# Attention of two layers: 32-row scores, mask off the matrix engine, other PSUM lines, values in two halves

### What is the reference?

```python
def _L2_attn_ref(z, W_qkv):                     # no mask
    qkv = jnp.einsum('bnd,ed->bne', z, W_qkv)
    qkv = qkv.reshape(b, n, k, 3, Dh).transpose(3, 0, 2, 1, 4)
    q, kk, v = (qkv[0], qkv[1], qkv[2])
    scores = jnp.einsum('bhnd,bhmd->bhnm', q, kk) * scale
    A = jax.nn.softmax(scores, axis=-1)
    out = jnp.einsum('bhnm,bhmd->bhnd', A, v)

def _L3_attn_ref(x, Wk, Wq, Wv, Wu, kln_w, kln_b, qln_w, qln_b):
    k = _ln((x @ Wk.T).reshape(b, t, h, s), kln_w, kln_b)      # layer norm of each head
    q = _ln((x @ Wq.T).reshape(b, t, h, s), qln_w, qln_b)
    v = (x @ Wv.T).reshape(b, t, h, s)
    dot = jnp.einsum('bqhs,bkhs->bhqk', q, k) * scalefactor
    dot = jnp.where(causal, -jnp.inf, dot)                     # keys after the query
    attn = jax.nn.softmax(dot, axis=-1)
    out = jnp.einsum('bhqk,bkhs->bqhs', attn, v).reshape(b, t, e)
    return out @ Wu.T
```

### What was edited?

- `k_one`, its DMA copies and its zeroing are gone. A matmul for scores or maxima takes the 32 partitions of its head, out of `q_st`, `k_st` and `q_less`, and no others.
- The maxima are made for two heads at a time, in pairs of PSUM banks (`best`, two pairs). In layer 2 VectorE reduces a pair in one instruction; in layer 3 it takes each head with `tensor_tensor_reduce`, which adds the mask (`after_q`, now 512 wide in f32) and writes the sum back to PSUM.
- In layer 3 no matmul adds a mask. After the exponential GpSimd clears the future part of the diagonal tiles of four heads with one `affine_select` (`keep_past`), and the values follow two key tiles behind the scores (`LAG = 2`, 1 in layer 2).
- All jobs that ScalarE empties (exponentials, stacks, projections, splits) share one line of three banks (`score`). The transposed maxima and the transposed output go through one job of a `best` pair (`MO`).
- `values` is issued in two column halves, with maxima and a score matmul between them.
- In layer 3 the mean of each head is taken off the weights of q and k once (`w_mean`) rather than off q and k in every batch.

```diff
-    UNITS = T * H4
-    HALF = UNITS // 2
+    PAIRS = T * H4 // 2
+    HALF = PAIRS // 2
+    LAG = 2 if causal else 1
...
-        k_one = [sb(f"k_one{g}", [P, H4, N], F32R) for g in range(G)]
-        probs = [sb(f"probs{i}", [P, N]) for i in range(2 * H4)]
+        probs = [sb(f"probs{i}", [P, H4, N]) for i in range(T)]
...
-        bank = banks(8)
-        best = Ring(sem, "best", bank[0:2], UNITS)
-        score = Ring(sem, "score", bank[2:6], G * T * H4)
-        pv = bank[6]
-        misc = Misc(sem, "misc", bank[7], pv, lists, (("QS", 0), ("MT", 0), ("QS", 2)))
+        best_scores = ctx.enter_context(nc.psum_tensor(f"a{layer}_best_scores", [P, 4, N], F32))
+        bank = banks(4)
+        best = Line(sem, "best", [best_scores[:, 0:2, :], best_scores[:, 2:4, :]], dve_lists)
+        score = Line(sem, "score", bank[0:3], act_lists)
+        pv = bank[3]
...
-            def maximum(ub, ug, n):
-                last = pe.matmul(bank[:, 0:keys(qt)], q_st[ug][:, qt * P:(qt + 1) * P], k_one[ug][:, h, 0:keys(qt)],
-                                 start=True, stop=not causal)
+            def maximum(kind, b, ug, n, *name):
+                qt, h0, h1 = heads_of(n)
+                bank = best.open(pe, kind, b, *name)
+                for i, h in enumerate((h0, h1)):
+                    last = pe.matmul(bank[:, i, 0:keys(qt)], q_st[ug][32 * h:32 * h + 32, qt * P:(qt + 1) * P],
+                                     k_st[ug][32 * h:32 * h + 32, 0:keys(qt)], start=True, stop=True)
+                last.then_inc(best.full, 1)
...
-                if causal:
-                    last = pe.matmul(bank[:, qt * P:(qt + 1) * P], ident16[:, :], after_q[:, :], start=False, stop=True)
...
+            def scores(kind, b, g, kt, h):
+                bank = open_score(kind, b, "E", g, kt, h)
+                pe.matmul(bank[:, rows(kt)], k_st[g][32 * h:32 * h + 32, kt * P:(kt + 1) * P],
+                          q_less[g % 2][32 * h:32 * h + 32, rows(kt)], start=True, stop=True).then_inc(score.full, 1)
+
+            def values(kind, b, par, g, kt, half):
+                columns = halves(kt)[half]
+                if half == 0:
+                    if kt == 0:
+                        pe.wait_ge(pv_free, b * G + (g + 1))
+                    if causal:
+                        pe.wait_ge(past_only, (b * G + g) * T + (kt + 1))
+                    score.done(pe, kind, b, "E", g, kt, 3)
+                if columns is not None:
+                    for h in range(H4):
+                        last = pe.matmul(pv[32 * h:32 * h + 32, columns], vaug[par][:, kt, H4 * g + h, :],
+                                         probs[kt][:, h, columns], start=(kt == 0 and half == 0),
...
+                        scores(kind, b, g, kt, 0)
+                        if unit[0]:
+                            maximum(kind, b, *unit[0], "S", g, kt, 0)
...
+                        scores(kind, b, g, kt, 1)
...
+                        scores(kind, b, g, kt, 2)
+                        if value:
+                            values(*value, 0)
+                        if unit[1]:
+                            maximum(kind, b, *unit[1], "S", g, kt, 1)
+                        scores(kind, b, g, kt, 3)
+                        if value:
+                            values(*value, 1)
...
+            def keep_past(kind, b, g, kt):
+                diagonal = probs[kt][:, :, kt * P:(kt + 1) * P]
+                score.done(pool, kind, b, "E", g, kt, 3)
+                pool.sem_inc(probs_seen, 1)
+                pool.affine_select(out=diagonal, in_=diagonal, compare_op=ALU.is_ge, fill=0.0, base=0,
+                                   pattern=[[0, H4], [1, P]], channel_multiplier=-1).then_inc(past_only, 1)
...
-                dve.tensor_reduce(maxima[ug % 2][:, qt, row:row + 1], bank[:, 0:keys(qt)], AX_X, ALU.max, negate=True)\
-                   .then_inc(best.free, 1)
...
+                if causal:
+                    dve.sem_inc(pair_seen, 1)
+                    for i, h in enumerate((h0, h1)):
+                        last = dve.tensor_tensor_reduce(
+                            bank[:, i, 0:keys(qt)], bank[:, i, 0:keys(qt)], after_q[:, N - keys(qt):N], 1.0, MASKED,
+                            ALU.add, ALU.max, maxima[ug % 2][:, qt, h, ROW_MAX:ROW_MAX + 1])
+                else:
+                    last = dve.tensor_reduce(maxima[ug % 2][:, qt, h0:h1 + 1, ROW_MAX], bank, AX_X, ALU.max)
+                last.then_inc(best.free, 1)
```

More of the change, by code:

```diff
@@ L974, in bank_of, with user_before, open, done @@
     def bank_of(self, kind, *name):
[L975 to L985, removed]
+        return self.banks[self.lists[kind].index(name) % len(self.banks)]
+    def user_before(self, kind, *name):
+        n, at = len(self.banks), self.lists[kind].index(name)
+        if at >= n or kind == "ahead":
+            return n
+        before = {"first": ("ahead",), "middle": ("first", "middle"), "last": ("middle",), "end": ("last",)}[kind]
+        ends = [(len(self.lists[m]) - 1 - at) % n for m in before]
+        return at + 1 + min(ends)
+    def open(self, eng, kind, b, *name):
+        back = self.user_before(kind, *name)
+        if kind != "ahead" or self.lists[kind].index(name) >= back:
+            eng.wait_ge(self.free, self.turn(kind, b, *name) - back)
+        return self.bank_of(kind, *name)
+    def done(self, eng, kind, b, *name):
+        eng.wait_ge(self.free, self.turn(kind, b, *name))
+    def filled(self, eng, kind, b, *name):
+        eng.wait_ge(self.full, self.turn(kind, b, *name))
+        return self.bank_of(kind, *name)
 def attention(nc, k, layer):
@@ L1016, in later, with act_jobs, dve_jobs @@
         return (g + n) // G, (g + n) % G
-    def part(kind):
+    def act_jobs(kind):
+        more, names = kind != "last", []
+        for g in range(G):
+            stacks = more or later(g, 3)[0] == 0
+            for kt in range(T):
+                job = [JOB_AT[g, kt]] if more and (g, kt) in JOB_AT else []
+                names.append(("E", g, kt, 0))
+                if kt == 0 and stacks:
+                    names.append(("QS", g))
+                if kt == 1 and stacks:
+                    names.append(("KS", g))
+                if kt == 3:
+                    names += job
+                names += [("E", g, kt, 1), ("E", g, kt, 2), ("E", g, kt, 3)]
+                if kt < 2:
+                    names += job
+        return names
+    def dve_jobs(kind):
         more, names = kind != "last", []
@@ L1022, in part @@
             for kt in range(T):
[L1023 to L1033, removed]
+                unit = more or later(g, 1 if kt < 2 else 2)[0] == 0
+                if unit:
+                    names.append(("S", g, kt, 0))
+                if kt == 2:
+                    names.append(("MO", g))
+                if unit:
+                    names.append(("S", g, kt, 1))
         return names
@@ L1110, in stacked, with heads_of @@
-        def stacked(kind, b, g):
-            db, ug = later(g, 3)
[L1113 to L1120, removed]
+                return None
+            return ug, (HALF, HALF + 2, 0, 2)[kt] + i
+        def heads_of(n):
+            return (QUERY_TILES[n // 2],) + ((2, 3) if n % 2 == 0 else (0, 1))
+        def stacked(kind, g):
+            db, ug = later(g, 3)
+            return None if kind == "last" and db else ug
@@ new lines, in valued, with group_before, group_behind @@
+        def valued(kind, b, par, g, kt):
+            g_, kt_, back = (g, kt - LAG, 0) if kt >= LAG else ((g - 1) % G, kt - LAG + T, int(g == 0))
+            if kind == "first" and back:
+                return None
+            before = kind if not back else {"middle": "middle", "last": "middle"}[kind]
+            return before, b - back, 1 - par if back else par, g_, kt_
+        def group_before(kind, g):
+            return g > 0 or kind != "first"
+        def group_behind(kind, g):
+            return kind != "last" or g < G - 1
@@ L1142, in _, with open_score @@
         def _(pe):
-            def open_misc(kind, b, *name):
-                pe.wait_ge(misc.free, misc.opens(kind, b, *name))
-                return misc.bank_of(kind, *name)
+            def open_score(kind, b, *name):
+                at, back = score.lists[kind].index(name), score.user_before(kind, *name)
+                if at >= back and score.lists[kind][at - back][0] == "SPLIT":
+                    which = score.lists[kind][at - back][1]
+                    pe.wait_ge(low_ready, 2 * (b if kind == "ahead" else b + 1) + (which + 1))
+                return score.open(pe, kind, b, *name)
             def turn_x(kind, b, i, nb, npar):
-                bank = open_misc(kind, b, "XT", i)
+                bank = open_score(kind, b, "XT", i)
                 pe.wait_ge(ln.out_ready, ln.count(nb))
@@ L1210, in turn_maxima @@
[L1210 to L1214, removed]
-                last.then_inc(misc.full, 1)
-            def scores(b, par, g, kt, h):
```

(120 more changed lines are left out.)

325 lines of the change are left out of this document (137 added, 188 removed).

### Where does the old version spend its time?

The page is one execution under the profiler, slowest core; times in us unless marked ns, Lnnn a source line. Parts: engine busy times, 40 slices in busy tenths (PEclk is TensorE's granted clock), DMA queues, the critical chain, the costliest instruction groups (busy, mean ns, idle before and its releaser), DMA issues. The chain is left out here.

```text
span 2662.4 us, 47394 instructions
## 1 busy us (share of the span) xinstructions
PE 2446.2 (92%) x14808; PEld 1752.0 (66%) x14808; DVE 1805.2 (68%) x4539; ACT 1405.1 (53%) x2519; POOL 384.1 (14%) x357
## 2 busy tenths in 40 slices
PE   5888788769999999899999999999996899999988
PEld 3444355435555555599999989999996566666657
DVE  5778878877777777565656655665657666666656
ACT  2444322216666676555655555565554466666654
POOL 1111243330000000011011000110002111111211
PEclk8999899879999999899999999999998799999999
DMA  3000000000000000200000010000000000000001
GB/s 80 0 0 0 1 0 0 0 12 17 19 19 16 17 16 16 64 1 0 16 17 0 0 33 1 0 0 1 0 0 0 20 17 21 18 17 18 21 5 32
DMA packets 28631, 34.41 MB, mean 13 GB/s; under 512 B 6065, under 2 KB 14910, under 8 KB 28478
## 3 DMA queue, kind: packets, MB, share of 16 engines
q1 hardware_dynamic: 24426, 29.18, 4.2%
q10 hardware_dynamic: 4052, 3.39, 0.5%
HBM read 13.67 MB, written 2.10 MB: 6 GB/s over the span
## 5 line engine op out<-in xcount | busy, mean ns | idle before, releaser
L1590 DVE TENSOR_REDUCE a_maxima<-a_bank 128x1 f32<-128x512 f32 (+3 forms) x1024 | 573.0, 586 | 257.5 <-PE a_bank L1207 143.4
L1413 ACT ACTIVATE a_probs<-a_bank 128x512 f32<-128x512 f32 (+3 forms) x1024 | 498.2, 521 | 278.9 <-PE a_bank L1221 137.8
L1790 PE MATMUL moe_bank<-moe_w,moe_hT 128*128 128x128 f32 x4096 | 475.5, 276 | 0.0
L1790 PEld LDWEIGHTS moe_bank<-moe_w,moe_hT 128*128 128x128 f32 x4096 | 467.3, 192 | 2.5
L1842 ACT ACTIVATE moe_hT<-moe_bank,moe_b 128x512 f32<-128x512 f32 x512 | 349.6, 689 | 225.8 <-PE moe_bank L1781 222.3
L1221 PE MATMUL a_bank<-a_q_less,a_k_one 128*128 128x512 f32 (+3 forms) x1024 | 428.0, 422 | 7.9 <-issue 4.7
L1204 PE MATMUL a_bank<-a_k_one,a_q_st 128*128 128x512 f32 (+3 forms) x1024 | 421.1, 414 | 13.1 <-DVE a_maxima L1590 6.0
L1221 PEld LDWEIGHTS a_bank<-a_q_less,a_k_one 128*128 128x128 f32 x1024 | 196.7, 193 | 189.8 <-ACT a_probs L1413 141.1
L1966 DVE SCALAR_TENSOR_TENSOR all_xm<-moe_bank,moe_cw,all_xm 128x128 f32 x512 | 143.9, 343 | 210.9 <-PE moe_bank L1790 210.9
L128 POOL TENSOR_TENSOR all_ln_rstd<-all_ln_var,all_minus_half 128x4 f32<-128x4 f32 x75 | 77.4, 1032 | 1201.7 <-DVE all_ln_var L117 1200.3
L1204 PEld LDWEIGHTS a_bank<-a_k_one,a_q_st 128*128 128x128 f32 x1024 | 204.2, 200 | 67.6 <-DVE a_maxima L1590 49.5
(11 more groups left out here) (307 smaller groups left out, 3662.7 us busy)
## 6 DMA issues: line engine op xcount, KB each, us to landing
a_k_one<-a_k_st SPq DMA_DIRECT2D x256, 64.0 KB, 2.0
moe_w<-L_ffn_w SPq DMA_DIRECT2D x4, 1024.0 KB, 5.3
out<-all_x SPq DMA_DIRECT2D x8, 256.0 KB, 2.3
load_raw<-L_ffn_We SPq DMA_DIRECT2D x1, 512.0 KB
all_w<-L_ffn_w ACTq DMA_DIRECT2D x2, 256.0 KB
all_w_hidden<-L_attn_W_hidden ACTq DMA_DIRECT2D x1, 256.0 KB
load_raw<-L_attn_qkv_w SPq DMA_DIRECT2D x1, 192.0 KB
load_raw<-L_attn_W_qkv SPq DMA_DIRECT2D x1, 192.0 KB
```

Source lines behind the costliest of these rows:

```text
L1413: act.activation(probs[(kt % 2) * H4 + h][:, rows(kt)], bank[:, rows(kt)], ACT.Exp, scale=SCALE)\
L1590: dve.tensor_reduce(maxima[ug % 2][:, qt, row:row + 1], bank[:, 0:keys(qt)], AX_X, ALU.max, negate=True)\
L1790: last = pe.matmul(bank[:, t * P:(t + 1) * P], hT[e % 2][:, f, t * P:(t + 1) * P], w2[wpar][:, e, f, :], start=(f == 0), stop=(f == F - 1))
```

### How fast was the old version?

| what | value |
|---|---|
| time, median of 3 runs | 2662.05 us (2659.65 to 2665.67) |
| profiled execution, its span | 2662.4 us |
| PE busy | 2446.2 us (92%), 14808 matmuls |
| DVE busy | 1805.2 us (68%) |
| ACT busy | 1405.1 us (53%) |
| POOL busy | 384.1 us (14%) |

### What happened to the run time?

Run time went up by 2.3%.

The changed kernel takes 2731.85 us (median of 4 runs, 2708.33 to 2764.32) against 2662.22 us before: a ratio of 1.023, 95% interval 1.0199 to 1.0261. It is slower, clear of the noise; whether by more than 2% the interval leaves just open. The profiled execution of the changed kernel is that longest one, with a mean granted TensorE clock of 0.845; the others had 0.857 to 0.869 and were 25 to 56 us shorter, before it was 0.959. Its layer 3 is therefore somewhat longer than that of a typical run.

A forecast was written before the change was run, and what follows sets the result against it. TensorE was taken to bound both attention stages, VectorE or ScalarE after the change. Savings of 93 us in layer 2 and 112 us in layer 3, together 205 us off 2662.22, gave 2,457 us, range 2,370 to 2,560.

The forecast's parts named there:

- Removing TensorE's work would move the pace to VectorE or ScalarE: Both attention stages: with TensorE relieved, VectorE or ScalarE sets the pace, 12.6 us a group in layer 2, 12.0 in layer 3.
- Neighbours on distinct row strips overlap: Layer 2 scores and maxima: 32-row matmuls on distinct row strips overlap, shrinking 7.4 us a group to about 3.
- The masks off TensorE and the other savings: Attention stages: 1,024 mask matmuls leave TensorE in layer 3; all savings give 93 us in layer 2, 112 in layer 3.
- handing over between engines: Both attention stages: handing over in order between three engines adds one to two us a group.
- VectorE's cost: Maxima: one of 2x512 saves about 0.1 us over two; VectorE near 11.1 us a group against 12.0, about 10 in layer 3.
- The risk that was named: Attention: narrow, interrupted work lowers TensorE's clock to 1.2 GHz, a group about 17.5 us, kernel about 2,760 us; slower 0.08.
- The row it rested on: Profile row for the ramp of layer 3 before the change: TensorE clock 0.70 with 47 of 80 us busy.

### Why was the prediction wrong?

The prediction was 2,457 us, range 2,370 to 2,560, with 0.90 on faster. Measured was 2,732 us, slower by 2.3%.

**The main cause.** The changed order alternates operand shapes on TensorE: scores and maxima on 32-row strips, values on 32-column strips, everything else on the full array. A turn from one to another is hardly overlapped: at full clock the next step starts 0.43 us after a 512-column 32-row matmul, where equal neighbours on 128 rows follow each other after 0.23 us. With the values in two halves, and scores between them, a key tile has four turns. In layer 3 TensorE's granted clock fell with it, from 0.99 to 0.55 (1.2 GHz most of the time), and that stage grew from 483 to 606 us in the profiled execution. The clock is the larger part of that loss: in layer 2, at 0.97, the changed order was faster than the old one with its turns included (ScalarE did 273 instructions in 200 us against 255), while half a round of values, 0.57 us there at full clock, took 1.01 us in layer 3. Only putting the two halves of the values next to each other, with not one matmul fewer, brought the kernel from 2,732 to 2,656 us and layer 3's clock to 0.72. Only putting 128-row scores back brought it to 2,676 us and the clock to 0.92. The 32-row operands alone, in the old order with its mask matmuls between the scores, took 3,328 us.

**Removing TensorE's work would move the pace to VectorE or ScalarE, at 12.6 us a group of four heads in layer 2 and 12.0 us in layer 3: wrong, and this is the step that failed.** It took the time between matmuls from a kernel in which neighbours nearly always have the same shape, and it took the full clock for granted. Measured were 15.4 us (492.7 / 32) and 18.9 us (606.3 / 32). What was removed in columns came back in part as turns and in part as the lower clock. TensorE stayed busy 180 to 191 of 200 us, while exponentials waited 337 us for it in all.

**Neighbours on distinct row strips overlap: right.** Four of them start within 0.01 us. The Trainium skill says so too (TensorE: Matmul & The Clock Gate, Part 3: such tiles start about 4 ns apart). The trace agrees. But the estimate that scores and maxima of a group shrink from 7.4 to 3 us assumed that all four heads find each other. The order makes about three batches of them per key tile, at 0.43 us each; 4 x 3 x 0.43 = 5.2 us (an estimate), before the clock is counted.

**The masks off TensorE and the other savings, 112 us in layer 3 and 93 us in layer 2: oversized.** With 128-row scores and the values in one piece, the exponentials of layer 3 span 469 us against 483, 14 us less and not 112, and those of layer 2 508 against 490, 18 us more and not 93 less. The masks did leave TensorE: each had moved it on by 0.13 us (a 512-column score with its mask took 0.36 us, one without 0.23 us; the 0.23 us of busy time of a mask is in part overlap). TensorE's busy time in layer 3 fell from 468 to 398 us. But its idle time rose from 15 to 71 us, in waits for ScalarE, VectorE and GpSimd. The one to two us a group that the prediction gave to handing over between engines was too little: this kernel takes 14.7 us a group in layer 3 (469 / 32), at a clock of 0.92.

**VectorE's cost: right.** A maximum over two heads takes 1.22 us, and in layer 3 the masked maxima left VectorE's busy time where it was, 314 us over the exponentials' span against 312.

**The risk that was named, that narrow and interrupted work costs TensorE its clock, at about 2,760 us: it is what happened in layer 3,** and it had been given 0.08. That its time came close is in part luck. Its 17.5 us a group in place of 15.5 us, in the 64 groups of both layers, add 128 us and give about 2,790 us, not 2,760; and measured were 18.9 us in layer 3 and only 15.4 us in layer 2.

The row it rested on (0.70 at 47 of 80 us busy) suggested that idle time is what lowers the clock, and a busy TensorE looked safe. The busy share was no guide: 1090.85 of 1091 us busy went with a clock of 0.51, and 444 of 514 us busy, in the kernel with the values in one piece, with 0.69. Nor do idle rows of the array explain it alone, since one more matmul on all 128 rows ahead of each score, 512 in each layer, left layer 3 at 0.53. With 32-row scores, more turns went with a lower clock (0.55 with the halves of the values apart, 0.72 with them together); with 128-row scores the clock stayed at 0.92 with the values in two pieces apart or in one, so the turns lowered it only together with the 32-row operands. One reading fits both, and no run tests it: two maxima and a score on 128 rows take 0.88 us at full clock from turn to turn, on 32 rows 0.43 us, so the 32-row kernel comes to its turns sooner.

The Trainium skill describes a kernel in which short idle gaps between groups of matmuls make the clock go up and down (TensorE: Matmul & The Clock Gate, "A second HAM failure mode: psum-queue depth-cycling"). The clock does move in layer 2 here, with 0.80 over one stretch of 200 us and 0.97 over the next, under the same program; but the trace does not show such gaps as the cause, as the lowest clock, 0.51, went with almost no recorded gap (1090.85 of 1091 us busy).

**What stays open.** How much of layer 3's 123 us is turns and how much is the clock is known only for single steps: a 32-row score with a 128-row mask took 0.30 us before, with both on 128 rows, 0.53 us with its turns at full clock and 0.84 us at half clock. Why the clock falls, by the number of turns or by the narrow operands themselves, no run separates. Which part of the new lines and order costs layer 2 its 18 us at full clock was not tried either; there TensorE's idle time rose from 10 to 30 us with its busy time unchanged. Nor was the mix tried that the numbers point to: 32-row scores in layer 2, where they are worth 28 us with the values together (480 against 508), and 128-row scores in layer 3, where they cost 34 us (503 against 469).

### What carries over to other kernels?

Packing small matmuls into strips of the array can pay, and it pays the more, the longer strips of the same kind stand next to each other. Here, with the values together, it gained 28 us in layer 2 and lost 34 us in layer 3, where the clock fell. Count the turns between row strips, column strips and the full array in the order of issue, and price each from the start-to-start time across such a turn, not from the pitch of equal neighbours. Do not cut a block of one shape in two to fit another between: it cost 76 us here. And take a matmul's price from its start-to-start distance, and the room that TensorE has from the granted clock as well as the busy share.

### What did the runs show of the hardware?

- A turn behind a 512-column 32-row matmul costs about 0.20 us at full clock (0.43 us to the next start, against 0.23 us between equal neighbours on 128 rows). In the kernel with an added 128-row matmul ahead of each score, a 32-row matmul starts 0.43 us after a 128-row one (802.68 to 803.11), and a 128-row one 0.43 us after a 32-row one (804.53 to 804.96).
- Two maxima and a score of 512 columns on 32-row strips take 0.43 us at full clock, turn included, against 0.88 us on 128 rows.
- TensorE's granted clock can stay near its lower level for a whole stage while the records show it busy almost without a gap: 0.51 at 1090.85 of 1091 us.
- When the clock wavers, so does the time. Over four runs of the changed kernel it ranged over 56 us with mean clocks of 0.845 to 0.869, while the kernel with 128-row scores and split values kept within 6 us.
